# Embedding with indices spread by DMA, and the norms of the first groups per group

**Profile.** One profiled execution on the slowest core, in us unless ns is written; L12 is line 12 of the kernel. 1 busy time (PEld: TensorE's weight loads), 2 busy tenths in 40 slices (PEclk: granted clock), 3 DMA queues, 4 the chain that ended last, 5 costly groups with the idle time before them and its releaser, 6 DMA issues.

```text
span 231.0 us, 5040 instructions
## 1 busy us (share of the span) xinstructions
PE 206.6 (89%) x1786; PEld 106.4 (46%) x1786; DVE 164.4 (71%) x448; ACT 143.2 (62%) x262; POOL 81.8 (35%) x190
## 2 busy tenths in 40 slices
PE   7799989658897698999998979899799999999995
PEld 7545547535455264646464636342243242332324
DVE  5688799668875566696685494849849848965663
ACT  2578771264766268767677855677766876657660
POOL 5407055007441663637389818449200000000000
PEclk9999999599999979999999999999999999999999
DMA  1380000000000000000000000015457155345402
GB/s 18 93 133 3 1 3 3 0 0 3 0 3 0 4 0 3 0 3 1 3 0 3 6 0 3 0 42 206 130 168 211 40 162 147 103 136 147 134 0 45
DMA packets 14712, 11.29 MB, mean 49 GB/s; under 512 B 9294, under 2 KB 10586, under 8 KB 14682
## 3 DMA queue, kind: packets, MB, share of 16 engines
q1 hardware_dynamic: 14302, 10.94, 17.5%
q10 hardware_dynamic: 386, 0.04, 0.1%
HBM read 9.80 MB, written 1.18 MB: 48 GB/s over the span
## 4 chain that ended last, share of the span: by engine, by line
PE 59%; DVE 22%; ACT 7%; issue 7%; POOL 4%; ACTq 0%; DVEq 0%; POOLq 0%
PE bank L1484 8%; PE bank L1379 7%; PE bank L1343 6%; PE bank L1331 4%; PE bank L1275 4%; DVE gy L882 4%; PE bank L1317 3%; PE bank L1351 3%; PE bank L1294 3%; PE bank L1208 3%; PE bank L1493 2%; PE bank L1230 2%; PE bank L1217 2%; PE bank L1177 2%; PE bank L1266 2%
## 5 line engine op out<-in xcount | busy, mean ns | idle before, releaser
L1141 ACT ACTIVATE hid<-bank,b_f,down 128x512 f32<-128x512 f32 x64 | 46.6, 772 | 18.9 <-PE bank L1379 18.9
L1484 PE MATMUL bank<-hid,w 128*64 128x512 f32 x128 | 34.5, 617 | 0.2 <-ACT hid L1141 0.2
L882 DVE SCALAR_TENSOR_TENSOR gy<-bank,b_f,gateb 128x512 f32<-128x512 f32 x32 | 23.7, 747 | 15.3 <-PE bank L1484 15.3
L719 DVE TENSOR_TENSOR ql<-bank,qh 128x512 f16<-128x512 f32 x32 | 21.8, 688 | 15.9 <-ACT qh L1032 15.9
L681 DVE TENSOR_TENSOR om<-bank,causal 128x512 f32<-128x512 f32 x32 | 20.5, 683 | 6.1 <-PE bank L1294 6.0
L1038 ACT ACTIVATE aT<-bank,down 128x512 f32<-128x512 f32 x32 | 20.2, 684 | 7.0 <-PE bank L1331 7.0
L1379 PE MATMUL bank<-xT,w_hi 128*128 128x512 f16 x64 | 24.5, 383 | 0.0
L1379 PE MATMUL bank<-xT,w_lo 128*128 128x512 f16 x64 | 24.3, 379 | 0.0
L1032 ACT ACTIVATE qh<-bank 128x512 f16<-128x512 f32 x32 | 19.0, 597 | 8.5 <-PE bank L1275 8.5
L1294 PE MATMUL bank<-qh,sTm 64*64 64x256 f16 x128 | 13.5, 273 | 7.5 <-DVE ql L719 2.9
L1331 PE MATMUL bank<-om,s 64*64 64x256 f32 x256 | 17.5, 389 | 0.0
(11 more groups left out here) (232 smaller groups left out, 460.6 us busy)
## 6 DMA issues: line engine op xcount, KB each, us to landing
gateb<-gate_d SPq DMA_DIRECT2D x64, 128.0 KB, 3.0
out_dram<-res SPq DMA_DIRECT2D x8, 128.0 KB, 1.9
w_raw<-in_L_ffn_W_dram SPq DMA_DIRECT2D x2, 256.0 KB
q_raw<-in_L_attn_Q_dram SPq DMA_DIRECT2D x2, 128.0 KB, 3.8
w<-in_L_ffn_W_dram SPq DMA_DIRECT2D x1, 256.0 KB
e_raw<-in_L_attn_E_dram SPq DMA_DIRECT2D x1, 128.0 KB
gate_d<-gT SPq DMA_DIRECT2D x4, 32.0 KB, 1.8
hid<-in_itok_BS_dram SPq DMA_DIRECT2D x5, 16.0 KB
```

The lines of the kernel that those rows point to most:

```text
L719: dve.tensor_tensor(ql[:, u, n, :], q_bank(g, n)[:, :], qh[:, u, n, :], ALU.subtract).then_inc(q_used, 1)
L882: dve.scalar_tensor_tensor(out=gy[:, u, k, :], in0=bank[3 + k][:, :], scalar=b2_f[:, k:k + 1], in1=gateb[:, u, k, :], op0=ALU.add, op1=ALU ...
L1141: act.activation(hid[:, e, :], bank[e % 2][:, :], ACT.Gelu, bias=b1_f[:, e:e + 1], scale=down[:, 1:2]).then_inc(hid_ready, 1)
L1484: mm = pe.matmul(bank[3 + k][o:o + D, :], w2[:, 2 * k + par, :], hid[:, 2 * k + par, :], start=True, stop=True)
```

**Starting point.**

| what | value |
|---|---|
| median of three runs | 233.97 us (233.76 to 236.84) |
| the profiled execution, its own time and its span | 232.75 us, 231.0 us |
| TensorE, VectorE, ScalarE, GpSimd busy | 89%, 71%, 62%, 35% |
| largest element of Q, per partition (VectorE) | starts at 12.14 us |
| first lookup matmul | 12.37 us |
| first matmul of the attention proper (L1294) | 51.72 us |
| TensorE busy from 12.4 to 33.0 us, granted clock | 20.60 of 20.60 us, 1.00 |
| TensorE busy from 33.0 to 43.0 us, granted clock | 7.58 of 10.00 us, 0.85 |
| TensorE busy from 43.0 to 55.0 us, granted clock | 8.99 of 12.00 us, 0.84 |
| TensorE busy from 55.0 to 76.0 us, granted clock | 17.81 of 21.00 us, 1.00 |

**Task.**

```python
def reference(x, i1, i2, i3, i4, i5, ...):   # six index tensors, 32 x 128
    combined = concat([E_et[x], E_fc[i1], E_sc[i2], E_of[i3], E_tt[i4], E_rc[i5]], -1)  # 6 x 16
    w_q = clip(round(W / (mean(abs(W)) + 1e-8)), -1, 1) * mean(abs(W))
    h = layer_norm(combined @ w_q.T + b) * gamma + beta
    s = layer_norm(h)
    # per head: (s Q s^T, lower triangle) applied to E s, summed over the heads
    h = h + attention(s, Q, E)
    # layer_norm, router, two of eight experts with gelu, weighted by softmax
    return h + experts(layer_norm(h))
```

**Modification.** The indices are converted once to bf16 (values below 128 are exact), written to a scratch tensor in device memory, and read back by DMAs with a broadcast source, so that every partition holds the index that its row is compared with (`token`). Group 0 is read directly from the inputs as int32 by DMAs on ScalarE's queue. The spreading matmuls, their ScalarE copies and the selection matrix go; `one_hot` is two instructions of 1024 columns a group. Mean and variance come from one more VectorE instruction a tile (`bn_aggr`) for each group in place of the batches and GpSimd's `h_variance`. Roots and reciprocals are taken per group. GpSimd makes the norms of groups 0 and 1 too. The loads of Q stand behind the first block of tokens, the maximum over partitions behind GpSimd's constants, and `fold_beta` moves from ahead of `turn(0)` into the first `attend`.

```diff
+    CHUNK = [0, 3, 1, 2]
+    TOKENS = [[(2, 0), (3, 1)], [(0, 0), (1, 0), (4, 1), (5, 1)]]
+    BLOCK = [(0, 1), (1, 3), (3, 5), (5, 7), (7, 8)]
+    block_of = [0, 1, 1, 2, 2, 3, 3, 4]
...
+        token = [a[:, :, :].rearrange("p e t -> p (e t)").bitcast(BF16).rearrange("p (c n) -> p c n", n=N)
+                 for a in (hid, gateb[:, :, :, :].rearrange("p u k t -> p (u k) t"))]
+        idx_i = sb("idx_i", [96, N // 16], I32)
+        idx_h = sb("idx_h", [96, N // 16], BF16)
+        idx_d = nc.dram_tensor("idx_d", [6, N], BF16, kind="Internal").ap()
...
+            for n, a in enumerate(idx):
+                sp.dma_start(idx_i[16 * n:16 * n + 16, :], a.rearrange("(a b) s -> a (b s)", a=16)).then_inc(s_idx, 16)
             sp.wait_ge(emb_zero, 1)
             for n in range(3, 6):
                 load_table(sp, n)
-            for n, a in enumerate(idx):
-                sp.dma_start(idx_i[n:n + 1, :], a.rearrange("(a b) s -> a (b s)", a=1)).then_inc(s_idx, 16)
+            sp.wait_ge(idx_ready, 1)
+            sp.dma_start(idx_d.rearrange("n (a x) -> (n a) x", a=16), idx_h[:, :]).then_inc(s_idx_d, 16)
+            sp.wait_ge(s_idx_d, 16)
+
+            def spread_tokens(b):
+                x = slice(BLOCK[b][0] * GC, BLOCK[b][1] * GC)
+                for k in range(2):
+                    for n, j in TOKENS[k]:
+                        r, rows = place[n][1], tables[n].shape[0]
+                        sp.dma_start(token[k][r:r + rows, j, x],
+                                     idx_d[n:n + 1, x].broadcast_to([rows, x.stop - x.start])).then_inc(s_token[k][b], 16)
+
+            sp.wait_ge(token_zero, 1)
+            spread_tokens(1)
             sp.dma_start(q_raw[0:D, :, :], Q.rearrange("h i j -> i h j")).then_inc(s_q, 16)
             sp.dma_start(q_raw[D:P, :, :], Q.rearrange("h i j -> i h j")).then_inc(s_q, 16)
+            spread_tokens(2)
             sp.dma_start(gam[:, :], gamma.rearrange("(a n) -> a n", a=1).broadcast_to([P, D])).then_inc(s_gam, 16)
             sp.dma_start(bet[:, :], beta.rearrange("(a n) -> a n", a=1).broadcast_to([P, D])).then_inc(s_gam, 16)
+            spread_tokens(3)
+            spread_tokens(4)
...
-            sp.dma_start(w2[:, :, :], W2.rearrange("e f d -> f e d")).then_inc(s_wgt, 16)
             sp.dma_start(b2_raw[:, :], b2.rearrange("(k a) d -> k (a d)", a=2)).then_inc(s_wgt, 16)
+            sp.dma_start(w2[:, :, :], W2.rearrange("e f d -> f e d")).then_inc(s_w2, 16)
...
+            pool.memset(token[1][64:P, 1, :].bitcast(I32), 0).then_inc(token_zero, 1)
+            pool.wait_ge(s_idx, 96)
+            pool.wait_ge(token_zero, 1)
+            pool.tensor_copy(idx_h[:, :], idx_i[:, :]).then_inc(idx_ready, 1)
...
-            def convert(k):
-                x = slice(2 * k * GC, 2 * (k + 1) * GC)
-                pool.tensor_copy(idx_b[0:6, x], idx_i[:, x]).then_inc(idx_more, 1)
-
-            convert(1)
-
-            pool.wait_ge(s_peak, 1)
-            pool.wait_ge(idx_more, 1)
-            pool.partition_all_reduce(peak_all[:, 0:1], peak[:, 0:1], P, RMAX).then_inc(s_amax, 1)
-            pool.wait_ge(s_amax, 1)
-            convert(2)
-            pool.wait_ge(idx_more, 2)
-            convert(3)
...
+            pool.wait_ge(s_peak, 1)
+            pool.partition_all_reduce(peak_all[:, 0:1], peak[:, 0:1], P, RMAX).then_inc(s_amax, 1)
...
+                lc = Steps(pool, pool_h, g * LN1, LN1)
+                pool.wait_ge(ln1_ready, g + 1)
+                wait(pool, h_ready, g)
+                lc.done(pool.tensor_tensor(hn[:, :, :], z[:, g * TG:(g + 1) * TG, :], over(mv1[:, :, 0], g), ALU.subtract))
...
+            embed_norm(0)
             embed_norm(1)
+            normal(0)
+            keep(0, 0)
             embed_norm(2)
-            h_variance(2)
-
-
-            pool.memset(minus_half[:, :], -0.5).then_inc(pool_ln3, 1)
+            normal(1)
             for g in range(NG - 1):
-                if g >= 1:
-                    keep(g + 1, (g + 1) % 2)
+                keep(g + 1, (g + 1) % 2)
...
+            def one_hot(g, u, k):
+                j = 2 - 2 * k
+                dve.wait_ge(s_token[k][block_of[g]], 16 * len(TOKENS[k]))
+                src = first_token[:, j:j + 2, :] if g == 0 else token[k][:, :, g * GC:(g + 1) * GC]
+                dve.tensor_scalar(hot[:, u, j:j + 2, :], src, row_id[:, 1 - k:2 - k],
+                                  None, ALU.is_equal).then_inc(hot_ready, 1)
+
+            one_hot(0, 0, 0)
+            dve.wait_ge(tab_hi, 1)
             product = bank[6][:, 0:NC * D].rearrange("p (c d) -> p c d", d=D)
-            link(dve.tensor_copy(tab[:, :, 0, :], product))
             dve.tensor_tensor(tab_f[:, :, :], product, tab[:, :, 0, :], ALU.subtract).then_inc(z_read, 1)
-            dve.wait_ge(z_read, 1)
-            link(dve.tensor_copy(tab[:, :, 1, :], tab_f[:, :, :]))
-            dve.tensor_tensor(tab[:, :, 2, :], tab_f[:, :, :], tab[:, :, 1, :], ALU.subtract).then_inc(tab_ready, 1)
-
-
-            def one_hot(g, u):
-                for c in range(NC):
-                    if c == 0:
-                        dve.wait_ge(spread, g * NC + 1)
-                        src = bank[0][:, :]
-                    else:
-                        dve.wait_ge(copied, g * 3 + c)
-                        src = idx_c[:, u, c, :]
-                    dve.tensor_scalar(hot[:, u, c, :], src, row_id[:, c:c + 1], None, ALU.is_equal).then_inc(hot_ready, 1)
+            one_hot(0, 0, 1)
...
+                dve.wait_ge(z_stats, (g + 1) * TG)
+                for t in range(TG):
+                    tt = bass.ds(g * TG + t, 1)
+                    dve.bn_aggr(row(mv1[:, tt, :]), row(stats[:, tt, :])).then_inc(z_var, 1)
+
+            def z_deviation(g):
+
+                dve.wait_ge(z_sd, g + 1)
+                dve.reciprocal(rstd1[:, tiles(g)], sd1[:, tiles(g)]).then_inc(ln1_ready, 1)
...
+            next_hots(1)
+            next_hots(2)
...
+            z_moments(0)
+            next_hots(3)
             dve.wait_ge(s_amax, 1)
             scales(0, 1)
-            embed_scalars(0, NA, 1, 1)
-            dve.wait_ge(zt_done, NG - 2)
-            one_hot(NG - 1, 1)
+            z_deviation(0)
+            z_moments(1)
+            next_hots(4)
+            z_deviation(1)
...
+            z_moments(2)
+            next_hots(5)
+            z_deviation(2)
             h_moments(0)
+            z_moments(3)
+            next_hots(6)
+            deviation(0)
+            z_deviation(3)
             h_moments(1)
-            dve.wait_ge(h_stats, 2 * TG)
-            moments(hstats, mean, 0, 2 * TG)
-            add_eps(0, 2 * TG)
-            z_moments(NG - 4)
-            dve.wait_ge(batch_sd, 2)
-            ch.done(dve.reciprocal(rstd[:, 0:2 * TG], tmp2[:, 0:2 * TG]))
-            ch.settle()
-            first_normal(0)
-            dve.wait_ge(s_pool, 3)
-            first_normal(1)
+            next_hots(7)
+            s_lower(0)
+            deviation(1)
+            h_moments(2)
+            s_lower(1)
...
+            act.wait_ge(first_zero, 1)
+            for k in range(2):
+                for n, j in TOKENS[k]:
+                    r, rows = place[n][1], tables[n].shape[0]
+                    act.dma_start(first_token[r:r + rows, 2 - 2 * k + j, :],
+                                  idx[n].rearrange("(a b) s -> a (b s)", b=TG)[0:1, :].broadcast_to([rows, GC])
+                                  ).then_inc(s_token[k][0], 16)
...
+            def z_root(g):
+                act.wait_ge(z_var, (g + 1) * TG)
+                act.activation(sd1[:, tiles(g)], mv1[:, tiles(g), 1], ACT.Sqrt, bias=eps[:, 0:1]).then_inc(z_sd, 1)
...
-            def spread_idx(g, first=False):
-                for c in range(NC):
-                    if not first:
-                        if c == 0:
-                            pe.wait_ge(hot_ready, (g - 1) * NC + 1)
-                        else:
-                            pe.wait_ge(copied, (g - 1) * 3 + c)
-                    pe.matmul(bank[c][:, :], sel[:, c * P:(c + 1) * P],
-                              idx_b[:, g * GC:(g + 1) * GC] if isinstance(g, int) else idx_b[:, bass.ds(g * GC, GC)],
-                              start=True, stop=True).then_inc(spread, 1)
...
+                order = (2, 3, 0, 1)
+                for i, j in enumerate(order):
+                    if i % 2 == 0:
+                        pe.wait_ge(hot_ready, g * 2 + i // 2 + 1)
+                    pe.matmul(bank[4 + u][:, :], tab[:, CHUNK[j], 0:2, :].rearrange("p k d -> p (k d)"), hot[:, u, j, :],
+                              start=(i == 0), stop=False)
+                if g == 0:
+                    pe.wait_ge(tab_rest, 1)
+                for i, j in enumerate(order):
+                    o = i % 2 * D
+                    mm = pe.matmul(bank[4 + u][o:o + D, :], tab[:, CHUNK[j], 2, :], hot[:, u, j, :],
+                                   start=False, stop=(i >= NC - 2))
...
+            for g in range(1, NG):
```

(223 more changed lines are left out.)

120 lines of the change are left out of this document (33 added, 87 removed).

**Outcome.** New time over old: 1.0381, so slower.

The changed kernel takes 243.87 us (median of 4 runs, 243.22 to 249.25), the kernel before 234.13 us (233.76 to 236.84). The ratio of the two is 1.0381, with a 95% interval of 1.0282 to 1.0479. The highest of the four runs, with a mean granted clock of 0.903 in place of 0.934, is not in the ratio. The prediction of 224 us had the wrong sign.

A forecast was written before the change was run, and what follows sets the result against it. The prediction took the loads, no longer TensorE, to limit the embedding. 10.5 us won ahead of the attention, less 3 for folding the biases, plus 2.5 for the late norms, gave 10 us less: 224 us, range 217 to 230.5.

The forecast's parts named there:

- the maximum over partitions ends near 22 us, and GpSimd's four norm steps of 0.65 us for each of groups 0 and 1 follow: Before the attention: Q issued near 12 us, maximum ending near 22 instead of 16.71, then GpSimd's norms, about 0.65 us a step.
- the first transpose of the attention near 32.5 us in place of 43.02: Start of the attention: after the norms of groups 0 and 1, the first transpose comes 10.5 us earlier.
- the last tokens in near 28 us, the last lookup ended near 31 us in place of 36.5: Embedding: nineteen or so issues at 0.64 us each, 4.2 MB in all, bring the last tokens near 28 us.
- 10.5 us won ahead of the attention: Before the attention: the gain from the first transpose at 32.5 instead of 43.02 us, the largest term of the sum.
- the folding of the biases costs 3 us in the first group of the attention: First group of the attention: folding the biases comes back as about 3 us of TensorE, largest part 1.94.
- the late batch of norms of groups 4 to 7 goes, 2.5 us: In the attention: the late batch of norms of groups 4 to 7 goes, an estimated gain of 2.5 us.
- slow broadcasts at 93 GB/s, 241 us: Token loads: 4.2 MB take 45 us, first transpose near 53, about 241 us; slower by over 2% had chance 0.06.

The follow-up runs named there:

- one block: The changed kernel with only the first block of tokens spread from the scratch tensor, groups 3 to 7 looked up with indices of groups 1 and 2: 240.09 us, 1.0256.

**Why the prediction was wrong.**

**The main cause.** After GpSimd has taken the maximum over partitions, its next `iota` or `tensor_tensor` starts, in every one of these kernels that takes it, only after a stop: 7.04 us at a DMA share of 0.01 (the kernel before) and 0.40 (one block), 10.31, 10.84 and 11.83 us at 0.89, 0.85 and 0.84. In the kernel before this stop lay ahead of the `iota` of `rank_i`, from 22.0 to 29.1 us:

```profile
29.07 0.13 POOL L370 IOTA rank_i<- 128x8 int32 x1 [7.04 <-issue]
```

It delayed nothing there, because GpSimd's first norm had to wait for VectorE until 31.4. The change moved the `iota` ahead of the maximum, gave GpSimd the norm of group 0 with its last input at 26.6 us, and let the token loads run through the stop, which took 11.83 us and ended at 34.09. With the maximum left out the kernel took 1.0045 times the kernel before in place of 1.0381, 7.9 us less. With the maximum kept but taken at 13.4 us, so that the stop was over when the norm's input came, it took 1.0042 times.

In the kernel before they stand ahead of the `iota`, at 22.05 and 22.08. A second pair stands ahead of the maximum itself, in the kernel before at 10.02 and 10.05 us, and the maximum starts 6.66 us later, at 16.71; so there is a stop on either side of it. In the changed kernel this pair stands at 10.72 and 10.75 us, and the idle time behind it (11.11 us) ends with VectorE's maximum of Q, so that a first stop can't be told from this wait. With the maximum left out both pairs are gone. What GpSimd does in the stops the profile does not show, and such a pair is not enough for one: the idle time around the pair at 2.10 us is only 0.49 us. In the kernel before, the stop ahead of the maximum is 6.66 us at a DMA share of 0.87, and the one behind it 7.04 us at 0.01; with the token loads beside it the stop behind the maximum took 10.3 to 11.8 us.

**How one late GpSimd step stopped TensorE.** VectorE's steps start in the trace in the order in which the kernel gives them. The statistics of group 0 (37.02 us), which need GpSimd's norm, stood ahead of the comparisons of group 6 (38.87) and group 7, so VectorE stood for 5.7 us and TensorE for 6.1 us inside the embedding. Within that stop the clock fell to half, and it stayed there from 36.1 to 42.9 us.

**Step: the maximum over partitions ends near 22 us, and GpSimd's four norm steps of 0.65 us for each of groups 0 and 1 follow.** This is the step that failed. Its first half was right (the maximum ran from 21.87 to 22.25 us). Its second half put the time between the maximum and the next step at nothing, and it was 11.83 us, of which 7.5 us lay behind the norm's last input (26.6 to 34.09). The kernel before showed it, as an idle time of 7.04 us with the releaser "issue" ahead of an `iota` that nothing waited for.

**Step: the first transpose of the attention near 32.5 us in place of 43.02.** It came at 46.05. The stop is 7.4 us of the miss, as the kernel without the maximum has it at 38.66. The other 6.2 us are there without the stop: the norm of group 0 started at 25.95 and not near 22.2, because its last input came only then from VectorE, and from its start to the first transpose it took 12.7 us and not 10.3. The input was late because VectorE's order puts it behind the comparison of group 3, which waited for tokens until 24.4 us; from there on the chain runs through VectorE's comparisons and statistics.

**Step: the last tokens in near 28 us, the last lookup ended near 31 us in place of 36.5.** The lookup ended at 45.2 us, and at 37.8 with the maximum left out: even then the embedding was no shorter than before. The sum had nineteen issues of 0.64 us; the queue had 24 of tokens and four of Q, gamma and beta, from 10.6 us on (the store to the scratch tensor took 4.8 us to land). The last issue was at 29.3, and the loads take 4.4 to 8.4 us from issue to landing. The first lookup came late too, at 14.82 us in place of 12.37. The sync queue issues the six index loads ahead of three of the tables, and TensorE waited for the last of these:

```profile
9.65 1.17 PE L1123 MATMUL bank<-ident,emb 128*97 128x128 f32 x4 [2.74 <-DMA emb<-in_L_tok_E_rc_dram]
```

**Step: 10.5 us won ahead of the attention.** Even with the maximum left out the first transpose comes only 4.4 us earlier than before, and the first mask of the attention 3.3 us earlier (49.36 against 52.62).

**Step: the folding of the biases costs 3 us in the first group of the attention.** The place was right and the size was wrong. The first group takes 5.8 us more from its mask to the next group's (16.17 against 10.34), and most of it runs at half clock: the largest part of the folding took 3.57 us in place of 1.94. With the folding moved into the wait ahead of the attention the first group took 10.1 us and the kernel 1.0111 times the kernel before, 6.3 us less than the changed kernel. This is the second part of the loss.

**Step: the late batch of norms of groups 4 to 7 goes, 2.5 us.** This came out near: the second group, in which the batch stood before (from 70.39 us), takes 12.4 us in place of 15.7, 3.3 us less. No run takes the batch apart from the rest.

**The rival: slow broadcasts at 93 GB/s, 241 us.** The time is near it, but the cause is another. By the prediction's own terms (first transpose 10 us later, 3 for the folding, 2.5 back) this rival gives 244.5 us and not 241. The loads ran at 192 GB/s from 12 to 24 us and 151 GB/s from 24 to 36 us. With 2.3 MB of them left out the kernel was still 1.0256 times the kernel before.

**What stays open.** With the maximum left out and the folding early, the kernel took 0.9896 times the kernel before. The two edits together give 11.3 us and one by one 14.2, which the intervals don't tell apart. Between the masks of the fourth and the fifth group the changed kernel loses 2.8 us; the stretch at half clock from 107.7 to 111.1 us lies there, and the rest was not followed. What giving GpSimd the norm of group 0, and VectorE a new order, costs by itself was not tested. What GpSimd does in the stop is not shown, nor why it was longer beside the token loads.

**What to carry to other kernels.**

Before an engine's order is changed, look at its idle times with no releaser, also where they cost nothing: a stop of 7 us behind GpSimd's maximum over partitions was free only because GpSimd had no work then. Put such an instruction, and the first one behind it that has this stop, where nobody waits for GpSimd, and away from heavy loads (7.04 us against 10.3 to 11.8): here the earlier place gave back 3.4% with all of the computation kept. The small fp32 matmuls of the folding cost less in a wait of TensorE than behind one (2.7% between the two places). Not tested here, but suggested by how VectorE held up the lookups: put work that needs a late partner behind the work that feeds TensorE in the order of the same engine.

**What the runs showed that was not expected.**

- The stop of GpSimd after its maximum over partitions is 7.04 us with the DMA engines at a share of 0.01 (the kernel before) or 0.40 (only the first block of tokens loaded), and 10.3, 10.8 and 11.8 us in three kernels with the token loads running (214, 172 and 157 GB/s in the stop). More GB/s did not go with a longer stop.
- Broadcast loads that spread rows of 1 or 2 KB from a scratch tensor over 4 to 128 partitions take 4.4 to 8.4 us to land when they follow each other, and single issues on the queue then take up to 1.95 us in place of 0.64.
- TensorE ran longer at half clock than it had stood. In the changed kernel, stretches at half clock of 6.8, 6.8 and 13.7 us began in or right behind stops of 2.7, 6.1 and twice 2 us. With a fourth of 3.4 us that is 30.7 us, against 10.2 us in the kernel before. The 13.7 us are there with the maximum left out too (46.9 to 60.6 us).
